# A 3x3 convolution by four row products in place of six, at the end of an attention and convolution kernel

### Which function is being tuned?

```python
def _L0_conv_ref(x, query_proj, key_proj, value_proj, out_proj):   # B=8, C=512, 32x32 pixels
    rx = x.reshape(B, C, -1).transpose(0, 2, 1)
    q = jnp.einsum('bnd,hkd->bnhk', rx, query_proj)
    k = jnp.einsum('bmd,dk->bmk', rx, key_proj)
    attn = jax.nn.softmax(jnp.einsum('bnhk,bmk->bnhm', q, k), axis=-1)
    v = jnp.einsum('bmd,dv->bmv', rx, value_proj)
    o = jnp.einsum('bnhm,bmv->bnhv', attn, v)
    return jnp.einsum('bnhv,dhv->bnd', o, out_proj).reshape(s)

def _L1_conv_ref(x, first_factor, core_tensor, last_factor, bias):  # ranks 128, 3x3
    weight = jnp.einsum('pqhw,op,qi->oihw', core_tensor, last_factor, first_factor)
    out = jax.lax.conv_general_dilated(x, weight, window_strides=(1, 1), padding=((1, 1), (1, 1)), ...)
    return out + bias[None, :, None, None]

x = x + _L0_conv_ref(_gn(x), ...)     # _gn: group normalisation, 32 groups
x = x + _L1_conv_ref(_gn(x), ...)
```

### What does the change do?

For a pair of output rows the four input rows d0..d3 of y are combined into d0 - d2, d1 + d2, d2 - d1 and d1 - d3. Each of these four is convolved along the row (3 taps) with its own core weights: the first row of the 3x3 core, the sum of its three rows, outer rows minus middle row, and the last row. The even output row is the first product plus half the sum of the second and third, the odd one is half their difference minus the fourth. The half factor is applied with the outputs. All of it stays in three passes of high and low parts. GpSimd makes the sums of core weights during the attention. y is kept in full by ScalarE; VectorE and GpSimd form the four combinations for each half of 16 rows (8 row pairs, 256 columns), ScalarE their high and VectorE their low parts. The pieces are now two halves; results are 512 columns wide, each in a PSUM bank of its own, four of the eight go by ScalarE and GpSimd, and each result is stored by itself.

```diff
-    PIECES = [(0, HALF), (HALF, HALF // 2), (HALF + HALF // 2, HALF // 2)]
-    RESULTS = len(PIECES) * CT
-    LAST_WITHIN = {(1, 5): 0, (1, 8): 1, (2, 5): 4, (2, 8): 5}
-    LAST_AFTER = [(), (2, 3), range(6, RESULTS)]
-    ADDED_BY_POOL = (6, 7)
-    STORED_BY_SYNC = [(0, 1), (1, 1), (2, 1), (3, 1), (4, 2), (8, 2), (10, 2)]
+    RESULTS = HALVES * CT
+    CONV_ORDER = [(("high", 1), ("high", 2), ("high", 0), ("high", 3), ("low", 1), ("low", 2), ("low", 0), ("low", 3)),
+                  (("high", 1), ("high", 2), ("high", 0), ("low", 1), ("low", 2), ("last", 0), ("last", 1),
+                   ("low", 0), ("high", 3), ("low", 3))]
+    FULL_BY_DVE, FULL_BY_POOL = [(0, 2), (0, 1), (1, 1), (1, 2)], [(0, 0), (0, 3), (1, 0), (1, 3)]
+    HIGH_BY_ACT = [(0, 2), (0, 0), (0, 3), (1, 0), (1, 3), (1, 1), (1, 2)]
+    LOW_BY_DVE = [(0, 1), (0, 2), (0, 0), (0, 3), (1, 1), (1, 2), (1, 0), (1, 3)]
+    PRODUCTS_END = [1, 2, 0, 3]
+    ADDED_BY_POOL = (0, 1, 2, 5)
+    STORED_BY_SYNC = (0, 1, 3, 2, 4, 6, 7)
...
+    CORE_OUTER_SUM_AT, CORE_SUM_AT, CORE_DIFFERENCE_AT, CORE_SUM_SPLIT_AT = (2, 2), (3, 0), (3, 2), (4, 0)
+    CORE_WEIGHTS_AT = {(2, 3): 0, (3, 3): 1, (4, 2): 2}
...
# GpSimd, among the attention's steps
+                if step == CORE_OUTER_SUM_AT:
+                    pool.tensor_tensor(core_outer, core_raw[:, 0:KW], core_raw[:, 2 * KW:3 * KW], ALU.add
...
+                    pool.tensor_tensor(core_sum, core_outer, core_raw[:, KW:2 * KW], ALU.add).then_inc(core_combined, 1)
...
+                    pool.tensor_tensor(core_raw[:, KW:2 * KW], core_outer, core_raw[:, KW:2 * KW], ALU.subtract
...
+                    split(kvqh[:, 0:KW, 0:P], kvql[:, 0:KW, 0:P], core_sum, core_sum_hi, core_sum_lo, 1)
...
# GpSimd, after y
+            for j, i in FULL_BY_POOL:
+                pool.wait_ge(y_kept, j + 1 if i == 0 else HALVES)
+                first = 0 if i == 0 else 1
+                pool.tensor_tensor(t_full[:, i, row_pairs(j), :], kept_rows(j, first), kept_rows(j, first + 2),
+                                   ALU.subtract).then_inc(t_pool, 1)
...
# ScalarE
+                hi(y_rows[:, 1 + ROWS * j:1 + ROWS * (j + 1), :], as_rows(y_bank[j]), y_kept)
+            act.wait_ge(columns_zeroed, 2)
+            for j, i in HIGH_BY_ACT[:-1]:
+                t_high(j, i)
+            keep_product_1(0)
+            t_high(*HIGH_BY_ACT[-1])
+            z_high(0, 0)
+            z_high(0, 1)
+            keep_product_1(1)
+            act.wait_ge(bias_loaded, 16)
+            keep_result(0)
+            keep_result(1)
+            z_high(1, 0)
+            z_high(1, 1)
+            for i in (2, 3):
+                keep_result(i)
...
# TensorE
+            def high_convolution(j, i):
+                if (j, i) == (0, 1):
+                    pe.wait_ge(t_first, 1)
+                else:
+                    pe.wait_ge(t_hi, HIGH_BY_ACT.index((j, i)) + 1)
...
+                bank = as_rows(product(j, i))
+                for kx in range(KW):
+                    wh, wl = core_weights(i, kx)
+                    pe.matmul(bank, wh, shifted(th, j, i, kx), start=(kx == 0), stop=False)
+                    pe.matmul(bank, wl, shifted(th, j, i, kx), start=False, stop=False)
+
+            def low_convolution(j, i):
+                pe.wait_ge(t_lo, LOW_BY_DVE.index((j, i)) + 1)
+                bank = as_rows(product(j, i))
+                for kx in range(KW):
+                    mm = pe.matmul(bank, core_weights(i, kx)[0], shifted(tl, j, i, kx), start=False, stop=(kx == KW - 1))
+                mm.then_inc(products_made, 1)
...
+            for j in range(HALVES):
+                for kind, i in CONV_ORDER[j]:
+                    if kind == "high":
+                        high_convolution(j, i)
+                    elif kind == "low":
+                        low_convolution(j, i)
                     else:
...
+                        last_factor(i)
+            for n in range(2, RESULTS):
+                last_factor(n)
...
# VectorE
+            def products_join(j):
+                dve.wait_ge(product_1_kept, j + 1)
+                dve.wait_ge(products_made, POINTS * j + PRODUCTS_END.index(2) + 1)
+                dve.tensor_tensor(product_sum[j], product(j, 2), product_1[j], ALU.add).then_inc(products_joined, 1)
+                dve.tensor_tensor(product_difference[j], product_1[j], product(j, 2), ALU.subtract
+                                  ).then_inc(products_joined, 1)
...
+            t_from_rows(inside(th, 0, 1), 0, 1, t_first)
+            t_complete(0)
+            t_complete(1)
+            for n in range(4):
+                t_low(n)
+            t_complete(2)
+            t_complete(3)
+            products_join(0)
+            z_rows(0, 0)
+            z_rows(0, 1)
+            t_low(4)
+            t_low(5)
+            dve.wait_ge(z_hi, 2)
+            lo(zl[:, half(0)], z_full[0], zh[:, half(0)], z_lo)
+            t_low(6)
+            t_low(7)
+            products_join(1)
+            z_rows(1, 0)
+            z_rows(1, 1)
+            for odd in range(2):
+                dve.wait_ge(z_hi, 3 + odd)
+                lo(of_parity(zl_rows, 1, odd), as_rows(z_full[1])[:, odd::2, :], of_parity(zh_rows, 1, odd), z_lo)
```

More of the change, by code:

```diff
@@ L42, in build_program @@
     MEANS, SUMMED = PARTS + 1, 2 * PARTS + 1
-    PADW, PADH = WID + 2, HGT + 2
+    PADW = WID + 2
     ROWS = HALF // WID
+    POINTS, ROW_PAIRS = 4, ROWS // 2
     BLK = HALF // 2
@@ L58, in build_program @@
     OUT_WEIGHTS_AT = {(2 * p + 6, 0): p for p in range(PAIRS)}
-    CORE_WEIGHTS_AT = {(2, 3): 0, (3, 0): 1, (3, 3): 2}
+    CORE_OUTER_SUM_AT, CORE_SUM_AT, CORE_DIFFERENCE_AT, CORE_SUM_SPLIT_AT = (2, 2), (3, 0), (3, 2), (4, 0)
+    CORE_WEIGHTS_AT = {(2, 3): 0, (3, 3): 1, (4, 2): 2}
     QUERY_WEIGHTS_SCALED_AT, QUERY_WEIGHTS_HIGH_AT, QUERY_WEIGHTS_LOW_AT = (
@@ L63, in build_program @@
     LAST_WEIGHTS_AT = (0, 1)
-    PIECES = [(0, HALF), (HALF, HALF // 2), (HALF + HALF // 2, HALF // 2)]
-    RESULTS = len(PIECES) * CT
-    LAST_WITHIN = {(1, 5): 0, (1, 8): 1, (2, 5): 4, (2, 8): 5}
-    LAST_AFTER = [(), (2, 3), range(6, RESULTS)]
-    ADDED_BY_POOL = (6, 7)
-    STORED_BY_SYNC = [(0, 1), (1, 1), (2, 1), (3, 1), (4, 2), (8, 2), (10, 2)]
-    Z_LOW_AFTER = {1: 1, 5: 2}
+    RESULTS = HALVES * CT
[8 more added lines that the diff above has]
+    STORED_BY_SYNC = (0, 1, 3, 2, 4, 6, 7)
     ADDED_BY_DVE = [n for n in range(RESULTS) if n not in ADDED_BY_POOL]
@@ L125, in build_program @@
         centred = [osum[:, c % 2, :] for c in range(CT)]
-        last_kept = [pf[:, 0, 0:HALF // 2], pf[:, 0, HALF // 2:HALF]]
+        last_kept = [*(core_raw[:, n * QT:(n + 1) * QT, :].rearrange("p a b -> p (a b)") for n in range(2)),
+                     wo_raw[:, 1, :], wo_raw[:, 2, :]]
         rect_wide = [core_raw[:, i * QT // 2:(i + 1) * QT // 2, :].rearrange("p a b -> p (a b)").rearrange(
@@ L130, in build_program @@
         late_centred, onorm_late = wo_raw[:, 0:CT - 1, :], wo_raw[:, PAIRS - 1, :]
-        yh = ph[:].rearrange("p a b -> p (a b)")[:, 0:PADH * PADW].rearrange("p (r w) -> p r w", w=PADW)
-        yl = pl[:].rearrange("p a b -> p (a b)")[:, 0:PADH * PADW].rearrange("p (r w) -> p r w", w=PADW)
+        y_rows = pf[:].rearrange("p a b -> p (a b)")[:, 0:(HGT + 2) * WID].rearrange("p (r w) -> p r w", w=WID)
+        t_full = wo_raw[:].rearrange("p i (r w) -> p i r w", w=WID)
+        th, tl = (t[:, 1:CT, :].rearrange("p a b -> p (a b)")[:, 0:POINTS * HGT // 2 * PADW].rearrange(
+            "p (i r w) -> p i r w", i=POINTS, w=PADW) for t in (oth, otl))
+        product_room = [t[:].rearrange("p a b -> p (a b)") for t in (osum, rbc)]
+        product_1, product_sum, product_difference = (
+            [room[:, n * BLK:(n + 1) * BLK] for room in product_room] for n in range(3))
+        z_full = [onorm[:], pf[:].rearrange("p a b -> p (a b)")[:, (HGT + 2) * WID:(HGT + 2) * WID + HALF]]
+        core_outer, core_sum = (wo_raw[:, p, 0:KW * P].rearrange("p (t n) -> p t n", n=P) for p in (2, 1))
         zh, zl = oth[:, 0, :], otl[:, 0, :]
+        zh_rows, zl_rows = (z.rearrange("p (r w) -> p r w", w=WID) for z in (zh, zl))
         bounce = nc.dram_tensor("bounce", [2, HALF], F32, kind="Internal").ap()
@@ L145, in build_program @@
         rec_bank = [ob[0:KD, 0, :], ob[0:KD, 1, :]]
-        y_bank, z_bank = [ob[:, 0, :], ob[:, 1, :]], [*st_bank[0:2], ring[:, 0, :]]
-        last_bank = [st_bank[2], st_bank[3], ob[:, 0, :], ob[:, 1, :]]
+        y_bank = [ob[:, 0, :], ob[:, 1, :]]
+        product_bank = [st_bank, [ob[:, 0, :], ring[:, 0, :], ring[:, 1, :], ob[:, 1, :]]]
+        last_bank = [*st_bank, ring[:, 0, :], ring[:, 1, :], ob[:, 0, :], ob[:, 1, :]]
         first_x_loaded, x_loaded = [sem(f"x0{j}_loaded") for j in range(HALVES)], [sem(f"x{c}_loaded") for c in range(CT)]
@@ L184, in build_program @@
         core_hi, core_lo = sem("core_hi"), sem("core_lo")
```

(174 more changed lines are left out.)

### Where does the old version spend its time?

The page is one execution under the profiler, slowest core; times in us unless marked ns, Lnnn a source line. Parts: engine busy times, 40 slices in busy tenths (PEclk is TensorE's granted clock), DMA queues, the critical chain, the costliest instruction groups (busy, mean ns, idle before and its releaser), DMA issues.

```text
span 281.4 us, 3677 instructions; the slowest of 8 cores (280.8 to 281.4 us)
## 1 busy us (share of the span) xinstructions
PE 271.9 (97%) x1209; PEld 222.9 (79%) x1209; DVE 206.8 (73%) x335; ACT 171.8 (61%) x214; POOL 161.8 (57%) x144
## 2 busy tenths in 40 slices
PE   7899999999999999999999999999999999999992
PEld 5677778888888888888888888888888887777892
DVE  2788798978869858985995898588755959684242
ACT  3568768877667767776775777565444897133001
POOL 7764497778847546763766567294344598331002
PEclk9999999999999999999999999999999999999997
DMA  6940400052014206113230601231002000000034
GB/s 178 304 161 2 112 1 2 3 131 38 19 47 86 56 1 132 13 47 82 53 56 2 130 1 23 49 83 6 15 1 19 1 21 0 0 0 3 0 149 151
DMA packets 15235, 15.35 MB, mean 55 GB/s; under 512 B 8048, under 2 KB 9328, under 8 KB 15216
## 3 DMA queue, kind: packets, MB, share of 16 engines
q1 hardware_dynamic: 14944, 14.85, 22.4%
q10 hardware_dynamic: 272, 0.26, 0.3%
HBM read 7.41 MB, written 2.13 MB: 34 GB/s over the span
## 4 chain that ended last, share of the span: by engine, by line
PE 91%; DVE 3%; DMA 2%; issue 1%; SPq 0%; DVEq 0%
PE ob L856 11%; PE st L830 10%; PE st L837 10%; PE ob L852 10%; PE ring L819 10%; PE ob L853 10%; PE ring L275 4%; PE ring L276 4%; PE ring L277 4%; DMA x<-x 2%; PE st L1149 1%; PE st L1156 1%; PE st L1150 1%; DVE nmax L1241 1%; PE st L275 1%; PE st L896 1%
## 5 line engine op out<-in xcount | busy, mean ns | idle before, releaser
L540 POOL TENSOR_TENSOR pl<-pf,ph 128x512 fp32r<-128x512 f32 x64 | 85.0, 1331 | 65.5 <-ACT ph L684 64.4
L1241 DVE TENSOR_REDUCE nmax<-ring 128x1 f32<-128x512 f32 x120 | 79.9, 682 | 18.6 <-PE ring L819 17.4
L684 ACT ACTIVATE ph<-st 128x1024 fp32r<-128x1024 f32 x64 | 65.7, 1026 | 34.3 <-PE ob L856 34.3
L681 ACT ACTIVATE pf<-st 128x1024 f32<-128x1024 f32 x64 | 65.8, 1028 | 19.1 <-PE st L837 12.8
L1164 DVE TENSOR_TENSOR pl<-pf,ph 128x512 fp32r<-128x512 f32 x64 | 68.5, 1072 | 1.9 <-ACT ph L684 1.0
L830 PE MATMUL st<-qa,ka 128*128 128x512 f32 x128 | 51.0, 399 | 0.0
L856 PE MATMUL ob<-pl,v 128*128 128x512 f32 x128 | 50.5, 395 | 0.5 <-DVE pl L1164 0.5
L837 PE MATMUL st<-qb,kb 65*128 65x512 f32 x128 | 50.9, 397 | 0.0
L852 PE MATMUL ob<-ph,v 128*128 128x512 f32 x128 | 50.6, 395 | 0.0
L853 PE MATMUL ob<-ph,v 128*128 128x512 f32 x128 | 50.2, 392 | 0.0
L819 PE MATMUL ring<-ka,qa 128*128 128x512 f32 x120 | 48.7, 409 | 0.6 <-DVE nmax L1241 0.6
(11 more groups left out here) (226 smaller groups left out, 376.1 us busy)
## 6 DMA issues: line engine op xcount, KB each, us to landing
qa<-qs SPq DMA_DIRECT2D x28, 128.0 KB, 4.0
qb<-qs SPq DMA_DIRECT2D x14, 128.0 KB, 3.7
rbc<-bounce SPq DMA_DIRECT2D x14, 128.0 KB, 5.0
out<-x SPq DMA_DIRECT2D x7, 256.0 KB, 2.3
x<-x SPq DMA_DIRECT2D x3, 512.0 KB, 7.6
wo_raw<-out_w SPq DMA_DIRECT2D x4, 256.0 KB, 5.4
wo_raw<-query_w SPq DMA_DIRECT2D x1, 768.0 KB, 11.0
core_raw<-core_w SPq DMA_DIRECT2D x1, 576.0 KB, 11.8
```

What stands on the lines that cost most here:

```text
L540: pool.tensor_tensor(pl[:, g % 2, cols], pf[:, g % 2, cols], ph[:, g % 2, cols].bitcast(F32), ALU.subtract).then_inc(low_pool, 1)
L681: act.activation(pf[:, g % 2, :], scores, ACT.Exp).then_inc(exp_full, 1)
L684: act.activation(ph[:, g % 2, :], scores, ACT.Exp).then_inc(exp_hi, 1)
L1241: dve.tensor_reduce(nmax2[:, t, j:j + 1], ring_bank(item), AX.X, ALU.max, negate=True).then_inc(max_read, 1)
```

### How long did it take before?

| what | us |
|---|---|
| median of 3 runs | 284.4 |
| lowest and highest run | 283.94, 300.32 |
| span of the profiled execution, slowest core | 281.4 |
| spans of all cores in it | 280.8 to 281.4 |
| busy in the span: TensorE, VectorE, ScalarE, GpSimd | 271.9 (97%), 206.8 (73%), 171.8 (61%), 161.8 (57%) |
| granted TensorE clock, dies 0 and 1 | 0.998, 0.998 |

### Faster or slower?

Change in run time: -1.2%.

The changed kernel takes 280.26 us (median of 4 runs, 279.75 to 281.43), the kernel before 284.17 (median of 4). The ratio is 0.9876 with a 95% interval of 0.9852 to 0.990, so 3.5 us less, between 2.8 and 4.2. Ratios leave out two slow runs, of 300.32 us with the kernel before and of 314.11 us with the kernel of the second experiment. The forecast was 282.2, in a range of 279.8 to 284.8.

A forecast was written before the change was run, and what follows sets the result against it. TensorE was taken to set the pace of the last 25 us. Its 3.2 us gain, less 1.0 for GpSimd's slowing and 0.3 for a wider last addition, gave about 2 us off: 282.2 us, range 279.8 to 284.8.

The forecast's parts named there:

- What bounds the kernel: Last 25 us: TensorE sets the pace; its core products fall from 13.4 to 9.0 us, gaining 4.4 if fed.
- The later start: First core product waits for ScalarE's copy of y and a VectorE sum; start slips from 257.04 to about 257.6.
- The waits in the middle and before the end: Convolution and second half's z: TensorE not fed everywhere, as z's preparation stands partly behind six more VectorE operations; ends near 273.
- GpSimd's slowing: Operations between SBUF tiles run longer beside GpSimd: eight low parts by some 0.2 us each, about 1 us reaching TensorE.
- The waits within the walk: TensorE's waits for inputs contained in the operation-by-operation timing from 257.6 to about 273: about 1.1 us, hand-overs not named.
- the walk: Tail's operations timed in order at 0.43 us VectorE, 0.4 ScalarE, 0.74 GpSimd: TensorE ends near 273, against 276.2.
- The last addition and the stores: End of the kernel: the last addition, of 512 columns, takes some 0.3 us longer; the stores that follow stay as before.
- The attention stays full: Attention steps: the added weight sums on GpSimd fall there, and TensorE is expected to stay full; no time was added.
- The way to a loss: After 257 VectorE becomes the chain and, with GpSimd's slowing, hands z over late: about 286 us; chance of slower 0.04.

The follow-up runs named there:

- the second experiment: The kernel before with only the new arrangement of results (two halves, eight 512-column results in own banks), nine direct taps kept: 284.51 us, ratio 0.9993.

### Why the direction and the range were right and the gain was larger than was said

**The main cause.** The time falls because TensorE, which sets the pace of the tail, issues 72 products of 256 columns in place of 27 of 512 and 54 of 256. Between its first core product and the last matmul it took 19.14 us before and 14.71 after. With 36 products put back into the changed kernel by issuing some of its products twice, and nothing else touched, that stretch was 18.84 us and the time 284.75 us, the kernel before's again (ratio 1.0023, 1.000 to 1.0047). With only the new arrangement of the results (two halves, eight results of 512 columns in banks of their own, four of them added by GpSimd), and the nine direct taps kept, the time was 284.51 us (ratio 0.9993, 0.9964 to 1.0022).

**What bounds the kernel: right.** The forecast took TensorE as the engine that sets the end and counted 13.4 us of products before and 9.0 after, a saving of 4.4 us. The stretch from the first core product to the last matmul fell by 4.43 us, but that the two agree so closely is partly luck. The arrangement of the results, which was no term of the forecast, shortens the stretch by 0.63 us without the new products (to 18.51 us), and loses 0.27 us of it again behind the last matmul; from there the new products gain 3.80 us.

**The later start: right.** The forecast had the first product slip by about 0.6 us, for a copy of y and a VectorE sum. It begins 0.45 us later after y's copy (0.75 to 1.20).

**The waits in the middle and before the end: the step that failed.** The forecast walked through the order of operations and arrived at 3.2 us less on TensorE, then took off another 1.0 us for VectorE running slower beside GpSimd: 2.2 in all. (With 0.3 us off for a wider last addition its terms come to 1.9 us, while the 282.2 that it gave lies 2.2 us below the 284.4 it started from; the 0.3 us between is not accounted for.) From the copy of y to the last matmul it was 3.98 us less (19.89 to 15.91). Two terms were too large.

- *GpSimd's slowing: 1.0 us was said, 0.33 measured.* With GpSimd's additions of results held back until z's low parts were written, the stretch was 14.38 us instead of 14.71. This 1.0 us was put in without a row that it comes from. The four low parts beside GpSimd's combinations of y did run longer, 2.79 us for four where two take 0.76 with GpSimd idle. But they run ahead of TensorE: another VectorE sum of 0.81 us in front of them left the stretch at 14.72 us.
- *The waits within the walk: about 1.1 us was said, 0.1 measured.* Without the slowing, TensorE's gain would be 3.98 + 0.33 = 4.31 us, against the 3.2 of the walk. The 72 core products at 0.125 us and the 24 of the last factor at 0.23 us take 14.3 us from the first start to the last. The walk went from 257.6 to about 273, which is 15.4 us, so it held about 1.1 us of waits; at which hand-overs, the forecast does not say. With GpSimd's additions held back the stretch was 14.38 us, within 0.1 us of the pace. (The remaining 0.1 us of the 1.1 is the start, said to slip by 0.6 us and measured at 0.45.) In the trace the convolution's high products of the second half, and the third and fourth results, stand where these hand-overs fall, and TensorE's only visible wait on data, the 0.33 us that GpSimd's additions cost, is at the fifth result's third product.

**The last addition and the stores: right.** The last addition, now of 512 columns, ends 1.18 us after the last matmul started instead of 0.91 (0.3 us was said), and the stores take 3.68 us instead of 3.70.

**The attention stays full: right, and a little better than that.** The added sums of weights on GpSimd cost nothing; from the first scores to the copy of y it is 225.64 us instead of 225.88. The six other kernels that were run bear that out: 225.87 in the one where the GpSimd work was as before, 225.63 to 225.67 in the five with the weight sums. Why it is shorter was not tried.

**The way to a loss: open only in one place.** VectorE as the chain was named as the way to a slower kernel. For the first inputs it has room: one more sum ahead of their low parts left the stretch at 14.72 us. Behind z of the second half it has none as long as GpSimd is adding results: one more sum there lengthened the stretch by 1.42 us, to 16.13, and by nothing (14.40 against 14.38) with GpSimd's additions held back.

### What carries over to other kernels?

Where one engine is full in the stretch that sets the end, count what the change takes from that engine, and then look for each new hand-over at what else it has to do in that time; here a hand-over cost time only where nothing stood beside it. A sum moved to GpSimd to relieve VectorE can hold VectorE up: here it counted whether a VectorE instruction with two SBUF inputs on the last chain met a long GpSimd instruction, not the average slowing. Kernels whose cores begin at different times are compared by stretches, not by spans: here the stretch agreed within 0.05 us over eight cores, while spans spread by up to 1.1 us.

### What did the runs show of the hardware?

A VectorE sum of 256 columns with both inputs in SBUF took 0.42 us with GpSimd idle (two in a row 0.76, as their records overlap a little). Beside GpSimd's sums its length went by where it met them. In the trace after, the four low parts of the first half took 0.70, 0.95, 0.96 and, behind GpSimd's last combination, 0.41 us, and the two low parts of z 1.06 and 0.41 us; in the run with one more VectorE sum ahead of them, one low part of z took 1.48 us. Over all cores of the changed kernel and the five runs that vary it, each of the 184 such sums that began while a GpSimd sum was running ended 0.28 to 0.29 us after it, and the other 320 took 0.41 to 0.43 us. A sum with one input in PSUM kept its 0.41 us while GpSimd worked (259.03 in the trace after). The forecast had taken the effect for an even slowing of some 0.2 us per instruction.

The Trainium skill, page "SBUF — State Buffer", section "SBUF: two separate sides", says that of a VectorE instruction with two SBUF inputs and a GpSimd instruction, where the latter reads SBUF, the one that starts first keeps the other fully blocked for the whole instruction. Its section "Who interferes with whom" says that a VectorE instruction with at most one SBUF input, outside the modes that use two ports, does not contend with GpSimd. The traces here agree with both, by the 0.28 to 0.29 us after GpSimd's end with two inputs in SBUF and by the 0.41 us with an input in PSUM.
